# Inverse row transform with real and imaginary modes in one product, two input buffers for the pixels, and the modes turned in two released steps

## The chip, the cores and the metric

The kernel runs on one core of a Trainium2 chip. TensorE (matrix products and transposes), VectorE (DVE), ScalarE (ACT) and GpSimd (POOL) each work through a stream of their own; the DMAs are issued from SyncE's queue (SP) and ScalarE's queue. The streams meet only through semaphores, which the kernel sets by hand. The metric is the time on the device of one execution in microseconds: a median of 1998.39 us over three runs before the change. Everything is fp32.

## The reference, cut to what matters

64 images of 64 x 64 pixels with 3 values per pixel go through a lift to 32 channels and four spectral layers. What follows them (two more pointwise layers, a state-space block of 16 states, a gated feed-forward block, two layer norms) is not touched.

```
x = coords @ fc0_w + fc0_b                                  # 3 -> 32 channels
for sw, cw, cb in four layers:
    x_ft = rfft2(x, norm='ortho')[:, :, :20, :20]           # 20 x 20 modes are kept
    out  = einsum('bixy,ioxy->boxy', x_ft, sw)              # mixes the channels, mode by mode
    x1   = irfft2(out padded to 64 x 33, norm='ortho')
    x2   = einsum('bchw,oc->bohw', x, cw) + cb              # 1x1 convolution of the pixels
    x    = gelu(x1 + x2)
```

## The kernel before

The transforms are products with small cosine and sine tables (`tabs`, filled by `dft_tables`). A layer has three phases. **Mixing** (`pe_mix`) multiplies all modes by the layer's weights; its code is straight. **Front** (`pe_front`, `dve_front`, `act_front`, `cut_modes`, `load_conv`) goes from modes to new pixels, one pair of images at a time: 32 pairs (`PAIRS`) in each of the four layers, 128 in all. **Back** (`pe_back` and its partners) goes from pixels to the next layer's modes in 16 rounds (`QUADS`) of two pairs; the last layer has the pointwise head (`pe_head`) in its place. The pixels (1 MB a pair) lie in DRAM in `xt_scratch`: the front loads a pair for the convolution and stores the new pair.

The change is in the front. For pair i, TensorE runs in this order:

1. `pe_inverse_w` (128 matmuls): the inverse transform along w. The stationary operand is a slice of `yt` of 40 rows (20 modes, real and imaginary parts interleaved) by 32 columns, the moving operand a 40 x 64 table. The real and the imaginary part of the result are two products (`r`), with two tables, in two strips of 32 output partitions.
2. `pe_conv` (16 matmuls of 512 columns): the 1x1 convolution of the loaded pixels `xt_in` into the four banks of `ps_p`.
3. `pe_turn_modes` (10 transposes) for pair i+1: the modes in `t_in` are turned into the first two banks of `ps_q`. It may start when VectorE has emptied these banks.
4. `pe_inverse_h` in two phases (64 matmuls): the inverse transform along h, added onto the convolution in `ps_p`. Phase 0 waits for all four copies of the inverse-w result.

GpSimd's `cut_modes` copies the modes of the next pair into `t_in`, one copy, once the transposes of the pair before have read it. VectorE copies three quarters of the inverse-w result to `z_px` (`inverse_w_out`) and then half of the turned modes to `yt` (`modes_out`); ScalarE copies the other quarter and the other half, runs the four GELUs of the pair (`act_pixels`) and issues the store. SyncE's `load_conv` has one buffer `xt_in`: the load of pair i waits on `pe_cv` until the convolution of pair i-1 has been done. `settle` puts one increment on TensorE behind the waits. TensorE's loop has one pair in its body; ScalarE's has two, with two store buffers.

In the profile every product is two PE records (fp32) and every transpose one. All products have line 120, so they are told apart by their operands: `ps_q<-tabs,yt` is inverse w, `ps_p<-z_buf,conv_w` the convolution, `ps_p<-tabs,z_buf` inverse h, `ps_q<-tabs,t_in` the transposes. An operand such as 64\*64 is rows x columns of the weights.

Of the kernel before, what the change touches and what calls it, by code (L numbers as in the profile page):

```python
# [8 lines left out]
ALU = mybir.AluOpType  # L9
# [21 lines left out]
def build_kernel(nc, t, out):  # L31
    with ExitStack() as ctx:
# [6 lines left out]
        def sem(name):  # L39
# [28 lines left out]
            "pe_waited", "consts_in", "zeroed", "bias_scaled", "raw_in", "f0_in",  # L68
            "x_pack0", "x_pack1", "x_pack2", "x_pack3", "pe_x", "x_dve", "x_act", "x_stored", "x_loaded",
# [4 lines left out]
            "xt_store0", "xt_store1", "xt_load", "xb_load0", "xb_load1", "pe_cv",  # L74
# [23 lines left out]
        xt_in = z_buf[:, 2048:4096]  # L98
# [3 lines left out]
        yt = yt_buf[:, 0:1024]  # L102
# [165 lines left out]
        def spread_weights(pool, l):  # L268
# [6 lines left out]
            pool.wait_ge(s["t_in_ready"], TURNS * l)  # L275
# [59 lines left out]
        def cut_modes(pool, l, i, image):  # L335

            if first(i):
                pool.wait_ge(s["c_dve"], MIX_DVE * (l + 1))
                pool.wait_ge(s["c_act"], MIX_ACT * (l + 1))
            reached(pool, "pe_s3", TURNS * l + i)  # L340
            dst = t_in[:, 0:640].rearrange("p (k b m) -> p k b m", b=2, m=64)[:, :, :, 0:40]
            src = modes_s[:, :, :, image].rearrange("p k m b -> p k b m")
            nc.gpsimd.tensor_copy(dst, src).then_inc(s["t_in_ready"], 1)  # L343

        def pe_turn_modes(pe, l, i):

            pe.wait_ge(s["t_in_ready"], TURNS * l + i + 1)
            if first(i):
                pe.wait_ge(s["c_dve"], MIX_DVE * (l + 1))
                pe.wait_ge(s["c_act"], MIX_ACT * (l + 1))  # L350
            else:
                pe.wait_ge(s["z_dve"], 2 * PAIRS * l + 2 * i - 1)
            settle(pe)
            for k in range(KXI):
                for r in range(2):
                    rows = slice(64 * r, 64 * r + 64)
                    last = pe.transpose(SLOT[0][r][:, 64 * k:64 * k + 64], t_in[rows, 128 * k:128 * k + 128],  # L357
                                        ident[rows, rows])
            last.then_inc(s["pe_s3"], 1)

        def modes_out(eng, copy, done, l, i, b):

            eng.wait_ge(s["pe_s3"], TURNS * l + i + 1)
            for e in range(2):
                src = ps_q[64 * b:64 * b + 40, 0:1024].rearrange("p (r x o) -> p o r x", r=2, o=CH)
                dst = yt[64 * e:64 * e + 40, 512 * b:512 * b + 512].rearrange("p (o x) -> p o x", x=32)
                last = copy(dst[:, :, 0:KEPT].rearrange("p o (r x) -> p o r x", r=2),  # L367
                            src[:, 16 * e:16 * e + 16, :, 0:KEPT // 2])
            last.then_inc(done, 1)

        def pe_inverse_w(pe, l, i):
# [4 lines left out]
            for half in range(2):  # L376
                for o in range(8):
                    for e in range(2):
                        for b in range(2):
                            for r in range(2):  # L380
# [13 lines left out]
        def pe_conv(pe, l, i):  # L394

            pe.wait_ge(s["x_ready"], X0 + 128 * l + 4 * i)
            if l:
                pe.wait_ge(s["xt_load"], 16 * (PAIRS * (l - 1) + i + 1))
            else:
                pe.wait_ge(s["x_loaded"], 64 * (i + 1))  # L400
            settle(pe)
            for a in range(4):
                for to in range(4):
                    rows = slice(32 * a, 32 * a + (CH if l else 3))
                    last = mm(pe, P_BANK[a][32 * to:32 * to + 32, :], conv_w[rows, CH * l:CH * l + CH],
                              xt_in[rows, 512 * to:512 * to + 512], start=True, stop=False)
# [1060 lines left out]
```

## Time and profile before

| | |
|---|---|
| median of 3 runs | 1998.39 us (1997.62 to 2003.63) |
| the profiled execution, its time / its span | 1993.58 us / 1990.8 us |
| busy in the span | PE 89%, VectorE 48%, ScalarE 47%, GpSimd 16% |
| mean granted TensorE clock | 0.949 of full speed |
| fronts of the four layers, first to last turn | 82 to 295, 476 to 694, 876 to 1095, 1278 to 1496 us |

A row of the timeline merges equal instructions in a row on one engine: start, length, engine, line, operation, operands, count, and in brackets how long the engine had been idle and what released it. PE and VectorE overlap, so what bounds a stretch is read from who waits, not from who is busy.

### The profile page before, as it was taken

The page shows a single profiled execution, that of the slowest core. Times are in us where ns is not written, and L with a number is a line of the kernel's source. Part 1 is how long each engine was busy: PE and PEld are TensorE (multiplying, and loading weights), DVE is VectorE, ACT ScalarE, POOL GpSimd, SP SyncE. Part 2 cuts the span into 40 slices and gives each one's busy share as a digit, 9 for nine tenths or more (in the row PEclk, how much of TensorE's full clock was granted, in tenths as well). Part 3 has the DMA queues.
Part 4 walks back from the last instruction along what each step waited for, and adds up shares of the span by engine and source line. Part 5 has one row for each costly group of instructions (what it writes and reads, how often), then busy time and mean ns, then how long its engine had stood idle before and what let it go on. Part 6 is the DMA issues. An engine that isn't in the chain of part 4 may idle for free.

```text
span 1990.8 us, 180898 instructions
## 1 busy us (share of the span) xinstructions
PE 1769.2 (89%) x84186; PEld 1376.9 (69%) x84186; DVE 962.1 (48%) x1445; ACT 944.4 (47%) x1668; POOL 322.6 (16%) x265
## 2 busy tenths in 40 slices
PE   5899998998999989989999799899999996677595
PEld 5687878997777789977777799777774553233242
DVE  2444443554444435544444355544441004999758
ACT  2355553453555534445555344455557887233322
POOL 6011124000111230001112400011110000354200
PEclk8899997999999979989999699999999998999898
DMA  5544455665888855658888565388886551000000
GB/s 110 116 171 183 168 195 215 237 230 158 316 310 313 321 213 227 240 150 316 308 316 313 192 248 228 154 305 314 314 313 242 213 213 64 0 0 0 0 0 21
DMA packets 92561, 395.62 MB, mean 199 GB/s; under 512 B 29777, under 2 KB 46289, under 8 KB 46545
## 3 DMA queue, kind: packets, MB, share of 16 engines
q1 hardware_dynamic: 74064, 260.43, 38.5%
q10 hardware_dynamic: 18432, 134.23, 16.5%
q8 instruction: 54, 0.88, 0.2%
q14 instruction: 11, 0.08, 0.0%
HBM read 256.21 MB, written 138.41 MB: 198 GB/s over the span
## 4 chain that ended last, share of the span: by engine, by line
PE 65%; DMA 16%; DVE 11%; issue 6%; ACT 1%; SPq 0%; POOL 0%; DVEq 0%; POOLq 0%; ACTq 0%
PE ps_p L120 27%; PE ps_q L120 26%; DMA z_buf<-xt_scratch 14%; DVE z_buf L945 4%; PE ps_q L515 3%; PE ps_p L515 3%; DVE px_buf L942 2%; DMA px_buf<-xt_scratch 2%; PE ps_q L357 2%; PE ps_p L857 1%; PE ps_p L819 1%; PE ps_q L149 1%; DVE px_buf L1006 0%; DMA xt_scratch<-px_buf 0%; DVE px_buf L996 0%
## 5 line engine op out<-in xcount | busy, mean ns | idle before, releaser
L391 DVE COPY z_buf<-ps_q 128x512 f32<-128x512 f32 x384 | 248.9, 688 | 349.1 <-PE ps_q L120 349.1
L120 PE MATMUL ps_q<-tabs,yt 40*32 40x64 f32 x32768 | 354.2, 228 | 26.6 <-issue 7.0
L120 PEld LDWEIGHTS ps_q<-tabs,yt 40*32 40x32 f32 x32768 | 335.9, 106 | 41.5 <-issue 41.2
L343 POOL COPY t_in<-modes 128x400 f32 (+1 forms) x132 | 119.0, 901 | 1230.0 <-PE ps_q L357 729.9
L458 ACT ACTIVATE px_buf<-ps_p 128x512 f32<-128x512 f32 x512 | 264.3, 603 | 95.1 <-PE ps_p L120 95.1
L120 PE MATMUL ps_p<-tabs,z_buf 64*64 64x64 f32 x16384 | 271.9, 221 | 0.0
L120 PEld LDWEIGHTS ps_p<-tabs,z_buf 64*64 64x64 f32 x16384 | 254.3, 136 | 8.8
L367 DVE COPY yt<-ps_q 40x320 f32<-40x320 f32 x264 | 127.5, 483 | 152.3 <-PE ps_q L357 150.5
L367 ACT COPY yt<-ps_q 40x320 f32<-40x320 f32 x264 | 111.3, 422 | 169.6 <-PE ps_q L357 168.0
L120 PE MATMUL ps_p<-z_buf,conv_w 32*32 32x512 f32 (+1 forms) x4096 | 151.0, 612 | 21.5 <-DMA z_buf<-xt_scratch 19.1
L391 ACT COPY z_buf<-ps_q 128x512 f32<-128x512 f32 x128 | 74.9, 585 | 176.0 <-PE ps_q L120 176.0
L120 PE MATMUL ps_p<-tabs,px_buf 64*64 64x40 f32 (+1 forms) x8448 | 145.4, 234 | 7.6 <-issue 7.6
L120 PEld LDWEIGHTS ps_p<-tabs,px_buf 64*64 64x64 f32 (+1 forms) x8448 | 139.9, 144 | 9.4 <-issue 9.3
L357 PEld LDWEIGHTS ps_q<-tabs,t_in 64*128 64x128 f32 x1320 | 52.1, 140 | 119.0 <-issue 119.0
L120 PE MATMUL ps_q<-tabs,h_w 64*64 64x40 f32 x7680 | 125.0, 228 | 7.8 <-issue 7.8
L120 PEld LDWEIGHTS ps_q<-tabs,h_w 64*64 64x64 f32 x7680 | 118.9, 137 | 11.6 <-issue 8.2
L120 PE MATMUL ps_q<-tabs,px_buf 64*64 64x40 f32 x4608 | 85.1, 236 | 14.0 <-issue 6.2
L120 PE MATMUL ps_q<-px_buf,fc 128*32 128x128 f32 (+1 forms) x1536 | 93.9, 391 | 2.9 <-ACT px_buf L458 1.9
L120 PEld LDWEIGHTS ps_q<-tabs,px_buf 64*64 64x64 f32 x4608 | 80.6, 145 | 18.4 <-issue 18.4
L1161 POOL TENSOR_TENSOR px_buf<-px_buf 128x1024 f32<-128x1024 f32 x32 | 76.5, 2392 | 89.5 <-DVE z_buf L945 89.3
L571 DVE COPY h_w<-ps_p 128x480 f32<-128x480 f32 x96 | 55.2, 575 | 62.2 <-PE ps_p L120 62.2
L1102 ACT ACTIVATE px_buf<-px_buf,w_raw 128x1008 f32<-128x1008 f32 x32 | 36.4, 1137 | 100.8 <-DVE px_buf L950 91.7
(209 smaller groups left out, 2198.2 us busy)
## 6 DMA issues: line engine op xcount, KB each, us to landing
px_buf<-xt_scratch SPq DMA_DIRECT2D x134, 1024.0 KB, 5.0
xt_scratch<-px_buf ACTq DMA_DIRECT2D x128, 1024.0 KB, 4.4
z_buf<-xt_scratch SPq DMA_DIRECT2D x96, 1024.0 KB, 5.1
w_raw<-in_sw SPq DMA_DIRECT2D x16, 400.0 KB, 10.3
px_buf<-in_x SPq DMA_DIRECT2D x4, 768.0 KB, 8.8
z_buf<-xr_scratch SPq DMA_DIRECT2D x128, 24.0 KB
xr_scratch<-z_buf SPq DMA_DIRECT2D x2, 768.0 KB, 7.9
xr_scratch<-g_b SPq DMA_DIRECT2D x2, 768.0 KB, 8.9
```

The costliest lines, as they stand in the source:

```text
L120: return pe.matmul(*a, skip_group_check=True, **k)
L343: nc.gpsimd.tensor_copy(dst, src).then_inc(s["t_in_ready"], 1)
L357: last = pe.transpose(SLOT[0][r][:, 64 * k:64 * k + 64], t_in[rows, 128 * k:128 * k + 128], ident[rows, rows])
L367: last = copy(dst[:, :, 0:KEPT].rearrange("p o (r x) -> p o r x", r=2), src[:, 16 * e:16 * e + 16, :, 0:KEPT // 2])
L391: return copy(z_px.rearrange("p (w o) -> p w o", o=CH)[:, :, c:c + 8], SLOT[half][e].rearrange("p (w o) -> p w o", o=8))
L458: nc.scalar.activation(xt_new[p][:, 512 * bank:512 * bank + 512], P_BANK[bank], ACT.Gelu).then_inc(s["x_ready"], 1)
L515: last = pe.transpose(dst, xt_b[p][rows, c:c + 128], ident[rows, rows])
L571: return copy(a_w[e].rearrange("p (m c) -> p m c", c=CH)[:, :, c0:c0 + cs], SLOT[n % 4][e][:, 0:40 * cs].rearrange("p (c m) -> p m c", m=40))
L942: V.tensor_tensor(scan_in[:, r], du[:, r], src[:, :], ALU.mult).then_inc(s["bu_done"], 1)
L945: V.tensor_tensor_scan(scan_h[:, r], decay[:, r], scan_in[:, r], 0.0, ALU.mult, ALU.add).then_inc(s["scan_done"], 1)
L1102: A.activation(dst, src, ACT.Exp, scale=now[:, 0:1]).then_inc(s["decay_ready"], 1)
L1161: nc.gpsimd.tensor_tensor(y_t[:, r], y_t[:, r], hc[:, r], ALU.add).then_inc(s["y_added"], 1)
```

## The change

- `pe_inverse_w`: real and imaginary parts come out of one product of 40 output columns with one table of 64 rows: 64 matmuls instead of 128. For this `yt` holds, beside the turned modes (real part, imaginary part), a second set (imaginary part, minus real part).
- `cut_modes`: four GpSimd instructions in place of one: real part, imaginary part, imaginary part again, and minus the real part, the last behind a wait for the first.
- `pe_turn_modes`: twenty transposes in two sets of ten (`v` = 0, 1), each with its own waits and its own release `pe_s3`. Set 1 goes to the third and fourth bank of `ps_q` and waits for VectorE's third copy and ScalarE's copy.
- `modes_out`: four copies an engine and pair in place of two, each set behind its own release.
- `pe_inverse_h`: 40 rows in place of 64.
- `load_conv`: two buffers, the second in the space of `px_buf` that the back phase uses. The load of pair i waits for the convolution of pair i-2; the load of pair 1 of a layer waits for the end of the mixing.
- TensorE's and SyncE's front loops have two pairs in their bodies and run 16 times a layer instead of 32.

```
-        xt_in = z_buf[:, 2048:4096]
+        xt_in = (z_buf[:, 2048:4096], w_blk[:, 8192:10240])
 def cut_modes(pool, l, i, image):
-            reached(pool, "pe_s3", TURNS * l + i)
-            nc.gpsimd.tensor_copy(dst, src).then_inc(s["t_in_ready"], 1)
+            reached(pool, "pe_s3", 2 * (TURNS * l + i))
+            for r in range(2):
+                nc.gpsimd.tensor_copy(turned[:, 0, :, :, r], src[:, :, :, r]).then_inc(s["t_in_ready"], 1)
+            nc.gpsimd.tensor_copy(turned[:, 1, :, :, 0], src[:, :, :, 1]).then_inc(s["t_in_ready"], 1)
+            pool.wait_ge(s["t_in_ready"], 4 * (TURNS * l + i) + 1)
+            pool.sem_inc(s["pool_waited"], 1)
+            nc.gpsimd.tensor_scalar(turned[:, 1, :, :, 1], turned[:, 0, :, :, 0], -1.0, None, ALU.mult).then_inc(
+                s["t_in_ready"], 1)
 def pe_turn_modes(pe, l, i):
+            for v in range(2):
...
+                    pe.wait_ge(s["z_dve"], 2 * PAIRS * l + 2 * i - 1 + v)
+                    if v:
+                        pe.wait_ge(s["z_act"], PAIRS * l + i)
+                settle(pe)
...
+                last.then_inc(s["pe_s3"], 1)
 def pe_inverse_w(pe, l, i):
-                            for r in range(2):
-                                to, c = 64 * b + 32 * r, 512 * b + 32 * (8 * half + o)
-                                last = mm(pe, SLOT[half][e][to:to + 32, o:o + 505:8],
-                                          yt[64 * e:64 * e + 40, c:c + 32],
-                                          g_w[(l + 1) % 2][64 * e:64 * e + 40, 64 * r:64 * r + 64], start=True, stop=True)
+                            c = 640 * b + 40 * (8 * half + o)
+                            last = mm(pe, SLOT[half][e][64 * b:64 * b + 40, o:o + 505:8], yt[64 * e:64 * e + 64, c:c + 40],
+                                      g_w[(l + 1) % 2][64 * e:64 * e + 64, 0:64], start=True, stop=True)
 def load_conv(sp, l, q, p):
+            if first(q) and p:
+                sp.wait_ge(s["pe_c"], NMIX * (l + 1))
+            else:
+                reached(sp, "pe_cv", PAIRS * l + (0 if first(q) else i - 1))
```

TensorE's front loop of a layer after the first, before the change (one pair of images; the third row is inverse w, `ISA` and `REGISTER_ALU` are instructions on registers):

```order
L432 UNCONDITIONAL_BRANCH
L432 ISA
L120 MATMUL ps_q<-tabs,yt 32x64 x128
L396 ISA
L398 ISA
L120 MATMUL ps_p<-z_buf,conv_w 32x512 x16
L347 REGISTER_ALU
L352 ISA
L357 MATMUL ps_q<-tabs,t_in 128x64 x10
L412 ISA
L413 REGISTER_ALU
```

The same place after the change; the first pair of the body up to its inverse h:

```order
L440 UNCONDITIONAL_BRANCH
L440 ISA
L120 MATMUL ps_q<-tabs,yt 40x64 x64
L404 ISA
L406 ISA
L120 MATMUL ps_p<-z_buf,conv_w 32x512 x16
L353 ISA
L359 ISA
L366 MATMUL ps_q<-tabs,t_in 128x64 x10
L359 REGISTER_ALU
L361 REGISTER_ALU
L366 MATMUL ps_q<-tabs,t_in 128x64 x10
```

Inverse w has half as many products of 40 instead of 32 columns, the turn has twenty transposes, and the body goes on with a second pair before it branches back.

GpSimd in its front loop, what was there and what is there now:

```order
-L343 COPY t_in<-modes 128x10x40
-L1264 REGISTER_ALU
-L1264 COMPARE_AND_BRANCH
...
+L344 COPY t_in<-modes 128x10x20
+L344 ISA
+L344 COPY t_in<-modes 128x10x20
+L345 COPY t_in<-modes 128x10x20
+L346 ISA
+L348 TENSOR_SCALAR t_in<-t_in 128x10x20
```

One copy of 40 columns became three copies and one product of 20, the last behind a wait.

## Rows read from the trace of the kernel before

**Rows 1.** Timeline, one pair without DMA wait (layer 1), from its inverse w on.

```profile
616.40 2.73 PE L120 MATMUL ps_q<-tabs,yt 40*32 40x64 f32 x256
617.91 1.94 DVE L391 COPY z_buf<-ps_q 128x512 f32<-128x512 f32 x3 [2.68 <-PE ps_q L120]
...
619.12 1.15 PE L120 MATMUL ps_p<-z_buf,conv_w 32*32 32x512 f32 x32
619.16 0.58 ACT L391 COPY z_buf<-ps_q 128x512 f32<-128x512 f32 x1 [1.24 <-PE ps_q L120]
...
620.21 0.52 PE L357 MATMUL ps_q<-tabs,t_in 64*128 64x64 f32 x10
...
620.66 2.10 PE L120 MATMUL ps_p<-tabs,z_buf 64*64 64x64 f32 x128
620.77 0.86 ACT L367 COPY yt<-ps_q 40x320 f32<-40x320 f32 x2 [1.02 <-PE ps_q L357]
620.77 0.98 DVE L367 COPY yt<-ps_q 40x320 f32<-40x320 f32 x2 [0.91 <-PE ps_q L357]
620.90 0.90 POOL L343 COPY t_in<-modes 128x400 f32 x1 [5.61 <-PE ps_q L357]
622.35 2.06 ACT L458 ACTIVATE px_buf<-ps_p 128x512 f32<-128x512 f32 x4 [0.73 <-PE ps_p L120]
...
622.94 2.73 PE L120 MATMUL ps_q<-tabs,yt 40*32 40x64 f32 x256 [0.18 <-issue]
```

**Rows 2.** Who waited for whom (engine, line <- releaser: us in total, times, longest).

```profile
PE ps_p L120 <- DMA z_buf<-xt_scratch: 19.1, 53, 1.1
```

**Rows 3.** Fronts of layers 0, 1: length, five engines busy, PEclk, DMA share, GB/s.

```profile
120.00:280.00 160.00, 156.24 (x10513) 128.66 (x10502) 70.68 (x123) 86.59 (x174) 22.54 (x25) 1.00 0.45 174
520.00:680.00 160.00, 152.12 (x10224) 125.03 (x10218) 69.78 (x120) 83.84 (x168) 21.67 (x24) 1.00 0.84 312
```

**Rows 4.** The page's costliest groups: busy us, mean ns of one | idle before.

```profile
L120 PE MATMUL ps_q<-tabs,yt 40*32 40x64 f32 x32768 | 354.2, 228 | 26.6 <-issue 7.0
...
L120 PE MATMUL ps_p<-tabs,z_buf 64*64 64x64 f32 x16384 | 271.9, 221 | 0.0
```

**Rows 5.** GpSimd's groups by shape (busy, mean ns | idle before).

```profile
L343 POOL COPY t_in<-modes 128x400 f32 x124 | 111.9, 902 | 707.4 <-PE ps_q L357 707.4
L1161 POOL TENSOR_TENSOR px_buf<-px_buf 128x1024 f32<-128x1024 f32 x32 | 76.5, 2392 | 89.5 <-DVE z_buf L945 89.3 <-POOL px_buf L1161 0.2
```

**Rows 6.** Timeline, start of layer 1's front.

```profile
475.44 0.86 POOL L343 COPY t_in<-modes 128x400 f32<-128x400 f32 x1 [151.85 <-DVE modes L323]
...
476.45 0.52 PE L357 MATMUL ps_q<-tabs,t_in 64*128 64x64 f32 x10 [1.85 <-POOL t_in L343]
...
477.01 0.98 DVE L367 COPY yt<-ps_q 40x320 f32<-40x320 f32 x2 [1.68 <-PE ps_q L357]
...
478.13 2.63 PE L120 MATMUL ps_q<-tabs,yt 40*32 40x64 f32 x189 [1.16 <-DVE yt L367]
...
482.10 1.28 PE L120 MATMUL ps_q<-tabs,yt 40*32 40x64 f32 x67 [1.34 <-issue]
...
483.30 2.01 PE L120 MATMUL ps_p<-z_buf,conv_w 32*32 32x512 f32 x32
...
485.24 0.50 PEld L357 LDWEIGHTS ps_q<-tabs,t_in 64*128 64x128 f32 x10 [1.66 <-issue]
...
492.94 0.39 PEld L357 LDWEIGHTS ps_q<-tabs,t_in 64*128 64x128 f32 x10 [0.84 <-issue]
```

**Rows 7.** Timeline, end of layer 1's front.

```profile
687.84 29.14 SPq L620 DMA_DIRECT2D px_buf<-xt_scratch  x6
...
700.85 1.97 PE L515 MATMUL ps_p<-tabs,px_buf 64*128 64x64 f32 x32 [1.47 <-DMA px_buf<-xt_scratch]
```

**Rows 8.** Critical chain inside the back phase: start, length, work.

```profile
740.26 2.47 PE ps_q L120 x160
```

**Rows 9.** The DMA queues from 464 to 500 us.

```profile
q8 instruction: 6, 0.10, 1.2%
```

**Rows 10.** All DMA queues from 340 to 460 us, in the back phase.

```profile
q1 hardware_dynamic: 6139, 29.20, 67.3%
```

More of the change, by code:

```diff
@@ L101, in build_kernel @@
         a_w = (h_w[:, 0:1280], h_w[:, 1280:2560])
-        yt = yt_buf[:, 0:1024]
+        yt = yt_buf[:, 0:1280]
         g_fc = (w_blk[:, 8192:12288], g_b[:, :])
@@ L274, in spread_weights @@
             pool.wait_ge(s["raw_in"], 64 * (l + 1))
[L275 removed]
+            pool.wait_ge(s["t_in_ready"], 4 * TURNS * l)
             for j in range(4):
@@ L339, in cut_modes @@
                 pool.wait_ge(s["c_act"], MIX_ACT * (l + 1))
-            reached(pool, "pe_s3", TURNS * l + i)
-            dst = t_in[:, 0:640].rearrange("p (k b m) -> p k b m", b=2, m=64)[:, :, :, 0:40]
-            src = modes_s[:, :, :, image].rearrange("p k m b -> p k b m")
-            nc.gpsimd.tensor_copy(dst, src).then_inc(s["t_in_ready"], 1)
-        def pe_turn_modes(pe, l, i):
[L347 to L354, printed above, removed]
-                for r in range(2):
[L356 to L359, printed above, removed]
@@ L361, in modes_out @@
-        def modes_out(eng, copy, done, l, i, b):
[L363 to L368, printed above, removed]
+            reached(pool, "pe_s3", 2 * (TURNS * l + i))
@@ new lines, in cut_modes @@
+            pool.sem_inc(s["pool_waited"], 1)
+            nc.gpsimd.tensor_scalar(turned[:, 1, :, :, 1], turned[:, 0, :, :, 0], -1.0, None, ALU.mult).then_inc(
+                s["t_in_ready"], 1)
+        def pe_turn_modes(pe, l, i):
+            pe.wait_ge(s["t_in_ready"], 4 * (TURNS * l + i + 1))
+            for v in range(2):
+                if first(i):
+                    pe.wait_ge(s["c_dve"], MIX_DVE * (l + 1))
+                    pe.wait_ge(s["c_act"], MIX_ACT * (l + 1))
+                else:
[3 more added lines that the diff above has]
+                settle(pe)
+                for k in range(KXI):
+                    for r in range(2):
+                        rows, c = slice(64 * r, 64 * r + 64), 640 * v + 128 * k
+                        last = pe.transpose(SLOT[v][r][:, 64 * k:64 * k + 64], t_in[rows, c:c + 128],
+                                            ident[rows, rows])
+                last.then_inc(s["pe_s3"], 1)
@@ new lines, in modes_out @@
+        def modes_out(eng, copy, done, l, i, b):
+            for v in range(2):
+                eng.wait_ge(s["pe_s3"], 2 * (TURNS * l + i) + v + 1)
+                src = ps_q[64 * b:64 * b + 64, 1024 * v:1024 * v + 1024].rearrange("p (r x o) -> p o r x", r=2, o=CH)
+                for e in range(2):
+                    dst = yt[64 * e:64 * e + 64, 640 * b:640 * b + 640].rearrange("p (o v x) -> p o v x", v=2, x=KEPT)
+                    last = copy(dst[:, :, v].rearrange("p o (r x) -> p o r x", r=2),
+                                src[:, 16 * e:16 * e + 16, :, 0:KEPT // 2])
@@ L392, in inverse_w_out, with pe_conv @@
                         SLOT[half][e].rearrange("p (w o) -> p w o", o=8))
-        def pe_conv(pe, l, i):
-            pe.wait_ge(s["x_ready"], X0 + 128 * l + 4 * i)
+        def pe_conv(pe, l, q, p):
+            pe.wait_ge(s["x_ready"], X0 + 128 * l + 8 * q + 4 * p)
             if l:
-                pe.wait_ge(s["xt_load"], 16 * (PAIRS * (l - 1) + i + 1))
+                pe.wait_ge(s[f"xt_load{p}"], 16 * (QUADS * (l - 1) + q + 1))
             else:
-                pe.wait_ge(s["x_loaded"], 64 * (i + 1))
+                pe.wait_ge(s[f"x_loaded{p}"], 64 * (q + 1))
             settle(pe)
@@ L405, in pe_conv @@
                     last = mm(pe, P_BANK[a][32 * to:32 * to + 32, :], conv_w[rows, CH * l:CH * l + CH],
-                              xt_in[rows, 512 * to:512 * to + 512], start=True, stop=False)
+                              xt_in[p][rows, 512 * to:512 * to + 512], start=True, stop=False)
             last.then_inc(s["pe_cv"], 1)
@@ L431, in pe_front @@
             pe_turn_modes(pe, l, 0)
-            with pe.Fori(0, PAIRS) as i:
-                pe_inverse_w(pe, l, i)
-                pe_conv(pe, l, i)
-                pe_turn_modes(pe, l, i + 1)
-                pe_inverse_h(pe, l, i, 0)
-                pe_inverse_h(pe, l, i, 1)
+            with pe.Fori(0, QUADS) as q:
+                for p in range(2):
+                    i = 2 * q + p
+                    pe_inverse_w(pe, l, i)
+                    pe_conv(pe, l, q, p)
+                    pe_turn_modes(pe, l, i + 1)
+                    pe_inverse_h(pe, l, i, 0)
+                    pe_inverse_h(pe, l, i, 1)
         def dve_front(dve, l):
@@ L1229, in _ @@
             for l in range(4):
-                load_conv(sp, l, 0)
+                load_conv(sp, l, 0, 0)
                 if l < LAST:
@@ L1234, in _ @@
                     load_tail(sp)
-                with sp.Fori(1, PAIRS) as i:
-                    load_conv(sp, l, i)
+                load_conv(sp, l, 0, 1)
+                with sp.Fori(1, QUADS) as q:
+                    for p in range(2):
+                        load_conv(sp, l, q, p)
                 if l < LAST:
```

35 lines of the change are left out of this document (18 added, 17 removed).

## The prediction, made before the changed kernel ran

> **What bounds the kernel now.** I read the timeline of a pair in the front first, then the waits, then the stretches of two fronts, and last the beginnings and ends of a front.
>
> In a pair without a DMA wait [rows 1] TensorE is never without work for longer than 0.2 us. Inverse w starts at 616.40, the convolution at 619.12, the turn at 620.21, inverse h at 620.66, the next inverse w at 622.94: segments of 2.72, 1.09, 0.45 and 2.28 us, a period of 6.54 us. All others wait for it: VectorE before its copies to `z_buf` for 2.68 us and before those to `yt` for 0.91, ScalarE 1.24, 1.02 and 0.73, GpSimd 5.61. So a microsecond taken from TensorE counts until one of these waits is used up; of work added to the others nothing counts until then. One wait stands ahead of TensorE: the load of the convolution's pixels, 53 times, 19.1 us in all [rows 2]. The two stretches of 160 us agree [rows 3] (the busy times are those of PE, PEld, VectorE, ScalarE and GpSimd): a pair has 256 + 32 + 10 + 128 = 426 PE records, so 10513 records are 24.7 pairs of 6.48 us in layer 0 (small loads), and 10224 are 24.0 pairs of 6.67 us in layer 1. The 0.19 us between them times 96 pairs is 18 us. The other phases aren't touched.
>
> **Inverse w.** 256 records end 2.73 us after the first start [rows 1]; one lasts 228 ns [rows 4], so (2.73 - 0.23) / 255 = 9.8 ns from start to start. The new product has 64 rows and 40 columns of weights and 64 moving columns. Nearest is inverse h: 64 x 64 weights, 64 moving columns, two halves of the rows and two of the columns in turn. Its 128 records end after 2.10 us at 221 ns each: 1.88 / 127 = 14.8 ns. The new inverse w has 128 records as well: 1.88 instead of 2.50 us, -0.62 us. Bounds: at the old 9.8 ns a record, 1.25 us less; if only the rounds over the array count (next paragraph), nothing. I take inverse h, which has the same tiles.
>
> The rows put 32 old rounds (256 records on 8 tiles of 64 x 32) at 2.50 us and 32 rounds of inverse h (4 tiles of 64 x 64) at 1.88 us. The Trainium skill, TensorEngine Tiling (Array Packing), "Available Configurations", gives 8 independent tiles for 64 x 32 and 4 for 64 x 64, so half the products on half the tiles are the same 32 rounds: by that rule the change gains nothing here (rival B). The trace disagrees in so far as equally many rounds take less with four tiles.
>
> **The second ten transposes.** Ten take 0.52 us from first start to last end [rows 1]; less one latency of 0.22 that is 33 ns each. The second set directly behind the first adds 10 x 0.034 = 0.34 us; with the whole segment of 0.45 it would be 0.45. Its wait is for VectorE's third copy, which ends at 617.91 + 1.94 = 619.85 in the row, 0.36 us ahead of the first turn, and for ScalarE's (619.74): both are there. I take 0.36.
>
> **The loop.** TensorE's end of inverse h and its next inverse w are 0.18 us apart ("issue"), at the branch back. Every second pair loses the branch: -0.09 us a pair (bounds 0 and -0.09). Inverse h with 40 rows: nothing, since it is the columns that are streamed (the 40-row inverse w was not quicker than its columns either).
>
> **What the others then have to do, and their cover.** The new period is 6.54 - 0.62 + 0.36 - 0.09 = 6.19 us.
> - VectorE: four copies of 0.49 in place of two. Set 0 starts as the first ten transposes end, set 1 follows it without a gap: 1.96 us after the end of set 0. TensorE needs them after 0.36 of set 1 and 2.2 of inverse h, about 2.4 us later, and a copy's release takes 0.14 (478.13 - 477.99 in [rows 6]). Spare: 0.3 us.
> - VectorE's three copies of inverse w end 617.91 + 1.94 - 616.40 = 3.45 us after its start; half an inverse w earlier by 0.31 makes 3.14. Set 1 wants them at 2.10 + 1.09 + 0.36 = 3.55. Spare: 0.3 to 0.4.
> - ScalarE: four copies are 1.72 us, the GELUs can start 622.35 - 620.77 + 0.36 = 1.94 us after the end of set 0, end 2.06 later, and the next convolution wants them some 0.6 us after that.
> - GpSimd: 400 elements are 902 ns, a tensor_tensor of 1024 is 2392 [rows 5], both 2.3 ns an element. Four instructions of 200: 4 x 0.46 = 1.8 us, with the wait 2.1 (bounds 1.8, and 3.6 if an instruction takes 0.9 whatever its length). It was idle for 5.61. Covered.
> - SyncE: the load of pair i now has two periods less a convolution, about 11 us, and landed in 5.1 to 5.6. In the order of its queue the second load of a layer stands behind the weights' loads, which wait for nothing but the spreading of this layer's weights, done before its mixing. Traffic rises with the pace: a share of 0.84 at 6.67 us is 0.90 at 6.19. I leave 3 of the 19.1 us of waits, so -16 us.
>
> In the steady part of a front (30 pairs in each of 4 layers) -0.35 x 120 = -42 us.
>
> **Start of a front.** Between mixing and inverse w lies a chain that nothing covers [rows 6]: one GpSimd copy (0.86), the turn, two VectorE copies (0.98). It grows by 1.2 us (GpSimd) and 1.0 us (two more copies). The first two pairs take 492.94 - 476.45 = 16.5 us instead of 13, with idle "issue" of 1.34 us inside the first inverse w and low clock. The code of the second pair is now new there too (616 weight loads and matmuls more to bring in), while the first pair has 256 fewer of them: I take +3 us a layer (bounds 0 and +6), +12 us in all, and count no gain in these two pairs.
>
> **End of a front.** TensorE waits 1.47 us for the first loads of the back phase, issued at 687.84 behind the last load of the front [rows 7]. They are now issued one pair earlier: -1.3 us in each of three layers, -4 in all (0 if the code behind is late as well).
>
> **Sum.** -42 - 16 + 12 - 4 = -50 us. The profiled execution took 1993.58 us (its span 1990.8), 4.8 below the median shown; 1993.6 - 50 = 1943.6, at the median's level 1948 us.
>
> **Rivals.**
> - **A. Half the gain:** a cover of 0.3 us is used up, most likely VectorE's second set of copies ahead of inverse w, or the DMAs at 0.90. Overrun by 0.15 to 0.3 us in 120 pairs it costs 18 to 36 us: 1966 to 1984 us. For it: the spare times are small and the copies now write 64 partitions. Against: all rows of other engines wait first.
> - **B. The product is worth its rounds:** inverse w stays 2.5 us. Then +0.27 x 120 = +32, -16, +12, -4 = +24 us: 2022 us. Against it stands inverse h at 1.88 us.
> - **C. Slower through the code of the longer loop.** TensorE's back phase loops over 128 + 80 products (4 records each, a weight load and a matmul in two passes) and 64 transposes (2): 960. One of its runs of 160 products' records takes 2.47 us without a break [rows 8], and while its rounds ran no queue for instructions appears at all, only q1 [rows 10]; where new code is entered there were 6 transfers of 16 KB [rows 9]. So 960 stay where they are. The front's body grows from 852 to 1232, beyond what the trace has shown to stay (426 x 2, and 616 x 2). If it does not, the 60 returns of the loop cost at least one break of the 1.34 us in [rows 6], +80 us, and if most of its blocks must come again three of them, +240 us. With the -50 of the forecast that is 2028 to 2188 us, and 2100 with two. It decides as soon as one block must be brought again each time.
>
> The Trainium skill, Runtime: NRT & Kernel Launch, "Instruction fetch mechanics", gives TensorE room for 2048 instructions in blocks of 256: by that, 1232 stay and C does not happen. The same section says that a taken branch outside a window of two blocks stalls for a fetch; by this the back phase's 960 would fetch on every round, and with the trace's empty queue it doesn't hold for TensorE.
>
> **Chances.** Forecast 0.67, A 0.15, B 0.05, C 0.08, and 0.05 that gain and loss cancel. A measurement of this kernel can tell 0.3% (6 us) from no change. Faster: 0.67 + 0.15 and a little of the last, 0.83; same 0.04; slower 0.13. The range reaches from all favourable bounds of the small terms (-0.45 a pair and starts at no cost: 1930) to the far end of A, 1984.
>
> **What would show it.** Right: 64 x 40 weights in a group of 16384 records with about 1.9 + 0.2 us a pair, 2640 transposes, a median period near 6.2 us in all four layers, no wait on `xt_scratch` loads beyond 3 us, GpSimd's wait at 3.5 us or more a pair. Wrong: inverse w still 2.7 us (B); idle "issue" at every second pair and transfers on q8 while a front runs (C); TensorE waiting on VectorE's `yt` copies at inverse w, or on `z_buf` copies at the second set (A).

## The result and the profile after

The changed kernel takes 1915.68 us (median of 4 runs, 1910.89 to 1928.05) against 1998.01 for the kernel before on the same chip (4 runs): 0.9593 times as much (95% interval 0.9552 to 0.9633). It is faster, by more than the range of the prediction allowed (1930 to 1984, likeliest 1948). The profiled executions are 1916.59 and 1993.58 us (spans 1914.8 and 1990.8): 77.0 us less where 50 were forecast. How far off that is depends on the kernel before, whose median moved more from job to job than the changed kernel's did: two later jobs have 1988.29 and 1919.14 us (0.9662), and 1976.55 and 1919.54 us (0.9716), so 69 and 57 us less.

Two pairs of layer 1 after the change (the answer to [rows 1]; start, length, engine, line, operation, tiles, records, idle time before and its releaser):

```profile
572.88 2.00 PE L120 MATMUL ps_q<-tabs,yt 64*40 64x64 f32 x128
574.04 1.89 DVE L399 COPY z_buf<-ps_q 128x512 f32<-128x512 f32 x3 [1.64 <-PE ps_q L120]
...
574.80 1.15 PE L120 MATMUL ps_p<-z_buf,conv_w 32*32 32x512 f32 x32
...
575.88 0.85 PE L366 MATMUL ps_q<-tabs,t_in 64*128 64x64 f32 x20
...
576.45 1.98 DVE L377 COPY yt<-ps_q 64x320 f32<-64x320 f32 x4 [0.53 <-PE ps_q L366]
...
576.66 2.10 PE L120 MATMUL ps_p<-tabs,z_buf 40*64 40x64 f32 x128
576.90 1.02 POOL L344 COPY t_in<-modes 128x200 f32 x2 [3.85 <-PE ps_q L366]
...
578.36 2.07 ACT L468 ACTIVATE px_buf<-ps_p 128x512 f32<-128x512 f32 x4 [0.19 <-PE ps_p L120]
...
578.58 1.99 PE L120 MATMUL ps_q<-tabs,yt 64*40 64x64 f32 x128
...
584.67 1.54 PE L120 MATMUL ps_q<-tabs,yt 64*40 64x64 f32 x94
```

The first pair takes 578.58 - 572.88 = 5.70 us, the second, which ends with the branch back, 584.67 - 578.58 = 6.09. Inverse w is 128 records in 2.00 us (256 in 2.73 before), the turn's 20 are 0.85 (0.52), inverse h is as long as it was. In the first pair inverse w follows inverse h without any idle time; VectorE's copies to `yt` end at 578.43, 0.15 us ahead of it. A copy's release took 0.14 us in the prediction's reading of [rows 6]; so this cover is used up, but not overdrawn. ScalarE now waits 0.19 us before its GELUs (0.73 before), GpSimd still 3.85.

The same by stretches of both fronts, against [rows 3] (length; busy of PE, PEld, VectorE, ScalarE, GpSimd; granted clock, DMA share, GB/s):

```profile
120.00:280.00 160.00, 157.96 (x8379) 129.29 (x8372) 103.11 (x189) 117.82 (x245) 59.56 (x110) 1.00 0.54 196
500.00:640.00 140.00, 138.07 (x7354) 113.21 (x7360) 90.52 (x168) 103.05 (x214) 52.24 (x96) 1.00 0.97 355
```

A pair has 128 + 32 + 20 + 128 = 308 records now: 5.88 us in layer 0, 5.86 in layer 1. The difference of 0.19 between the two layers is gone, although the DMAs in layer 1 went from a share of 0.84 to 0.97. Of waits for the loads no row is left (19.1 us in [rows 2]); what TensorE waits for in a front is this (us, times, longest):

```profile
PE ps_q L366 <- POOL t_in L348: 12.7, 4, 3.4
PE ps_q L120 <- DVE yt L377: 7.2, 4, 1.8
```

Both are the start of a front, four times each: 12.7 / 4 = 3.2 us for GpSimd and 1.8 for VectorE (7.6 / 4 = 1.9 and 4.7 / 4 = 1.2 before). The costliest groups answer to [rows 4] and [rows 5], the last line to [rows 9] for the whole span:

```profile
L344 POOL COPY t_in<-modes 128x200 f32 (+1 forms) x264 | 134.3, 541 | 988.5 <-PE ps_q L366 506.9
...
L120 PE MATMUL ps_q<-tabs,yt 64*40 64x64 f32 x16384 | 268.7, 222 | 27.2 <-issue 12.2
...
L348 POOL TENSOR_SCALAR t_in<-t_in 128x200 f32<-128x200 f32 x132 | 94.3, 715 | 0.1
```

```profile
q8 instruction: 61, 1.00, 0.2%
```

**Where the 76 us of the span went.** In TensorE's records I took the first start of each turn. From the first to the last turn of a front it was 213.0, 217.3, 218.8 and 217.9 us, and is 196.1, 200.5, 199.2 and 199.6: -71.6 us. Everything outside is -4.5, and that can't be told from scatter: the stretches between two fronts lie between 175 and 186 us in all kernels of this study (181.0, 182.3, 183.3 before), and scatter by some us between two executions of the same one (181.2, 177.4, 179.3 here; 179.6, 182.1, 180.5 in a second execution). Inside, the first three pairs of the four fronts grew from 93.4 to 110.0 us (+16.7), and the other 116 pairs shrank by 88.2, 0.76 each. Their parts, as the mean over pairs 4 to 32, in us from first record to first record:

```
                          inverse w to  convolution  turn to    inverse h to    pair
                          convolution   to turn      inverse h  next inverse w
before, layer 0           2.74          1.08         0.45       2.24            6.52
before, layer 1           2.91          1.08         0.45       2.24            6.70
after, layer 0            1.96          1.08         0.77       2.09            5.90
after, layer 1            1.96          1.08         0.78       2.08            5.90
before, loads left out    2.65          1.07         0.46       2.23            6.41   (e9)
after, loads left out     1.93          1.08         0.83       2.24            6.07   (e8, layer 1; one pair in the loop)
```

The start of layer 1's front, against [rows 6]:

```profile
461.49 0.97 POOL L344 COPY t_in<-modes 128x200 f32<-128x200 f32 x2 [148.21 <-DVE modes L323]
...
462.89 0.70 POOL L348 TENSOR_SCALAR t_in<-t_in 128x200 f32<-128x200 f32 x1
...
463.74 0.83 PE L366 MATMUL ps_q<-tabs,t_in 64*128 64x64 f32 x20 [3.12 <-POOL t_in L348]
...
466.43 3.65 PE L120 MATMUL ps_q<-tabs,yt 64*40 64x64 f32 x128 [1.85 <-DVE yt L377]
```

```profile
474.45 0.74 PE L120 MATMUL ps_q<-tabs,yt 64*40 64x64 f32 x40
478.74 2.59 PE L120 MATMUL ps_q<-tabs,yt 64*40 64x64 f32 x88 [3.55 <-issue]
...
488.04 0.58 PE L120 MATMUL ps_p<-tabs,z_buf 40*64 40x64 f32 x18 [2.96 <-issue]
488.69 3.48 PE L120 MATMUL ps_q<-tabs,yt 64*40 64x64 f32 x128
```

GpSimd's start to the turn is 2.25 us (1.01), the turn to inverse w 2.69 (1.68): the chain grew by 1.24 and 1.01, as forecast. Then the first pass over the code stops twice, in the second pair's inverse w for 3.55 us and in its inverse h for 2.96; before there was one stop of 1.34. One transfer of 16 KB on the queue of instructions begins within each of the two stops, at 476.4 and at 485.7 us. The inverse w at 466.43 and 488.69 take 3.65 and 3.48 us instead of 2.0: the granted clock is at the lower of its two levels (1.2 GHz) in such a stretch, 0.50 in this row (0.56 from 488.6 to 492.3 us), whose columns are those of the two above:

```profile
465.00:471.00 6.00, 4.57 (x160) 3.74 (x160) 3.23 (x6) 1.59 (x4) 1.88 (x4) 0.50 0.01 3
```

### The profile page after: what moved, and what is told of

Its sections match the earlier page's. It is cut to its first block, busy times and chain, and to the rows that moved or that the text cites. A ratio compares the mean times of both kernels' runs of the same rounds, so it can differ in the third digit from the quotient of the medians.

```text
span 1914.8 us, 152102 instructions
## 1 busy us (share of the span) xinstructions
PE 1698.5 (89%) x69122; PEld 1317.9 (69%) x69122; DVE 1082.3 (57%) x1709; ACT 1055.7 (55%) x1932; POOL 491.0 (26%) x661
## 4 chain that ended last, share of the span: by engine, by line
PE 77%; DVE 11%; issue 6%; DMA 2%; ACT 2%; POOL 0%; DVEq 0%; SPq 0%; POOLq 0%; ACTq 0%
PE ps_p L120 33%; PE ps_q L120 29%; PE ps_q L366 5%; DVE z_buf L959 4%; PE ps_q L529 3%; PE ps_p L529 3%; DMA xt_scratch<-px_buf 2%; DVE px_buf L956 2%; PE ps_p L871 1%; PE ps_p L833 1%; ACT px_buf L468 1%; PE ps_q L149 1%; DVE px_buf L1020 1%; DVE yt L377 0%; DVE px_buf L1010 0%
## 5 line engine op out<-in xcount | busy, mean ns | idle before, releaser
L344 POOL COPY t_in<-modes 128x200 f32 (+1 forms) x264 | 134.3, 541 | 988.5 <-PE ps_q L366 506.9
L377 DVE COPY yt<-ps_q 64x320 f32<-64x320 f32 x528 | 255.1, 483 | 96.0 <-PE ps_q L366 90.5
L120 PE MATMUL ps_q<-tabs,yt 64*40 64x64 f32 x16384 | 268.7, 222 | 27.2 <-issue 12.2
L120 PE MATMUL ps_p<-tabs,z_buf 40*64 40x64 f32 x16384 | 272.4, 221 | 9.8 <-issue 9.8
L377 ACT COPY yt<-ps_q 64x320 f32<-64x320 f32 x528 | 222.6, 422 | 103.8 <-PE ps_q L366 99.3
L120 PEld LDWEIGHTS ps_q<-tabs,yt 64*40 64x40 f32 x16384 | 252.4, 117 | 34.5 <-issue 34.5
L120 PEld LDWEIGHTS ps_p<-tabs,z_buf 40*64 40x64 f32 x16384 | 254.0, 135 | 19.1 <-issue 10.4
L366 PEld LDWEIGHTS ps_q<-tabs,t_in 64*128 64x128 f32 x2640 | 95.9, 140 | 123.0 <-issue 123.0
L366 PE MATMUL ps_q<-tabs,t_in 64*128 64x64 f32 x2640 | 113.9, 230 | 12.7 <-POOL t_in L348 12.7
L120 PE MATMUL ps_q<-px_buf,fc 128*32 128x128 f32 (+1 forms) x1536 | 93.4, 391 | 3.2 <-ACT px_buf L468 2.2
L348 POOL TENSOR_SCALAR t_in<-t_in 128x200 f32<-128x200 f32 x132 | 94.3, 715 | 0.1
```

Of the source, the lines that this page charges most:

```text
L120: return pe.matmul(*a, skip_group_check=True, **k)
L344: nc.gpsimd.tensor_copy(turned[:, 0, :, :, r], src[:, :, :, r]).then_inc(s["t_in_ready"], 1)
L348: nc.gpsimd.tensor_scalar(turned[:, 1, :, :, 1], turned[:, 0, :, :, 0], -1.0, None, ALU.mult).then_inc(s["t_in_ready"], 1)
L366: last = pe.transpose(SLOT[v][r][:, 64 * k:64 * k + 64], t_in[rows, c:c + 128], ident[rows, rows])
L377: last = copy(dst[:, :, v].rearrange("p o (r x) -> p o r x", r=2), src[:, 16 * e:16 * e + 16, :, 0:KEPT // 2])
```

## Experiments

All times are medians; a ratio is to the kernel before in the same job. That one took 1976.6 to 1998.0 us in the four jobs (1976.7 and 1988.3 in two jobs on one chip), the changed kernel 1915.7, 1919.1 and 1919.5: times of different jobs aren't subtracted below, and what lies inside a front is read from the traces. The kernel before has one trace, of an execution of 1993.58 us.

**Products alone, products with a longer loop, loop and buffers alone.** e1 has the new products, copies and releases, but one pair in the loops and one input buffer:

```
-        xt_in = (z_buf[:, 2048:4096], w_blk[:, 8192:10240])
+        xt_in = z_buf[:, 2048:4096]
...
-            with pe.Fori(0, QUADS) as q:
+            with pe.Fori(0, PAIRS) as i:
```

> The changed kernel with its new products, copies and sets of transposes, but one load buffer and one pair in TensorE's and SyncE's loops, as before the change. Theory 1 (the load is a cycle: convolution, issue, landing, convolution, 1.3 + 5.2 + 0.2 = 6.7 us, and the quicker pair only waits longer for it): layer 0, whose loads are small, has a period of 6.02 us, layers 1 to 3 stay at 6.6 to 6.8, the wait of the convolution for the load grows from 19 us to some 60 us, and the time is 1975 to 1990 us. Theory 2 (the load costs the 0.2 us a pair that it did before): 6.2 us in layers 1 to 3 and 1945 us. By both the stalls on new code at the front's start shrink to those of before, since the body has 616 instructions.

Measured: 1993.99 us, ratio 1.0080 (1.0051 to 1.0109). TensorE's waits in e1:

```profile
PE ps_p L120 <- DMA z_buf<-xt_scratch: 43.9, 88, 1.5
...
PE ps_p L120 <- DMA z_buf<-xr_scratch: 18.5, 27, 1.2
```

That is 0.8% slower than the kernel before, and 4 us above the range of theory 1. The fronts take 869.4 us, as in the trace before (867.0), with pairs of 6.86 us (mean from turn to turn) in layer 0 and 6.60 to 6.67 in the others; where the 17 us between the two medians lie is open, since the kernel before has no trace in this job. A single buffer closes a cycle: the convolution releases it, the load runs, the next convolution starts. The cycle is no shorter for shorter products, so their gain turns into waits; without the loads the same kernel has pairs of 6.0 to 6.1 us (e8 below). I had not expected it of layer 0, whose loads are small: its cycle of 6.9 us is the longer one.

e3 keeps the two pairs of the loop and gives both the same buffer:

```
-        xt_in = (z_buf[:, 2048:4096], w_blk[:, 8192:10240])
+        xt_in = (z_buf[:, 2048:4096], z_buf[:, 2048:4096])
```

> The changed kernel with both load buffers in the same place, the load of pair i behind the convolution of pair i-1. Theory 1 (load cycle of 6.7 us): layers 1 to 3 go from 5.9 to 6.6 to 6.8 us a pair, +70 to +80 us, about 1990 us, and layer 0 stays at 5.77 and 6.02. Theory 2 (0.2 us a pair, as the waits were before): +18 us, 1935 us.

Measured: 2017.71 us, ratio 1.0222 (1.0193 to 1.0251), against 0.9714 of e4 in the same job, which is as fast as the changed kernel (below). With the new products in place, the second buffer is worth 5%. Theory 1 had 1990 us: layer 0, which it left at its pace, went to 6.93 us a pair as well. Against e1, in the same job, the second pair in the loop costs e3 24 us; 22 of them lie in the first three pairs of the fronts (below). In e3's waits:

```profile
PE ps_p L120 <- DMA z_buf<-xt_scratch: 58.6, 87, 1.8
```

e2 does the opposite: the old products, 40 x 32, with two pairs in the loop and two buffers. TensorE's loop body is then 2 x 852 = 1704 instructions instead of 1232.

```
-            with pe.Fori(0, PAIRS) as i:
-                pe_inverse_w(pe, l, i)
+            with pe.Fori(0, QUADS) as q:
+                for p in range(2):
+                    pe_inverse_w(pe, l, 2 * q + p)
```

> The kernel before with the two load buffers and the loops of two pairs alone; products, transposes and copies as before. Theory 1 (segments add up): every second pair loses its branch, 6.51 becomes 6.5 and 6.2 in turn (a mean of 6.35), the waits for loads go (19 us), each front's start grows since the body is 1704 instructions that come in at about 3.5 us per 256; together 1960 to 1985 us. Rival (what stays on the engine ends between 1248 and 1704 instructions): each of the 60 returns pays a transfer, above 2060 us.

Measured: 3115.92 us, ratio 1.5757 (1.5674 to 1.5841). The queue of instructions over the span, TensorE's longest wait, and a stretch of layer 1's front:

```profile
q8 instruction: 509, 8.34, 1.2%
```

```profile
PE ps_q L120 <- issue: 688.1, 259, 7.2
```

```profile
909.84 2.52 PE L120 MATMUL ps_p<-tabs,z_buf 64*64 64x64 f32 x128
918.29 0.46 PE L120 MATMUL ps_q<-tabs,yt 40*32 40x64 f32 x13 [5.92 <-issue]
920.99 2.04 PE L120 MATMUL ps_q<-tabs,yt 40*32 40x64 f32 x128 [2.25 <-issue]
924.46 1.92 PE L120 MATMUL ps_q<-tabs,yt 40*32 40x64 f32 x115 [1.43 <-issue]
```

That is rival C: 509 transfers of 16 KB instead of 61, (509 - 61) / 60 = 7.5 for each return of the loop on the mean. They aren't spread evenly. The queue of instructions in layer 1 (860 to 1300 us) and in layer 2 (1560 to 1850), and layer 1's row, with the columns of [rows 3]:

```profile
q8 instruction: 111, 1.82, 1.9%
q8 instruction: 36, 0.59, 0.9%
860.00:1300.00 440.00, 263.55 (x10644) 184.54 (x10650) 73.63 (x125) 87.32 (x175) 22.04 (x25) 0.62 0.33 123
```

In layers 0, 1 and 3 every round but the first brings nine, and takes 33 to 37 us; in layer 2 the same body brings 0, 2 or 7, and a round takes 20.5 us. So 1704 instructions lie so near the limit that they stay in some rounds of one layer; what decides it no run shows. The time isn't all stops: the mean granted clock was 0.62 in this stretch of layer 1, and 0.743 over the span (0.949 before), so the products between the stops ran slower too. The three stops in this inverse w alone are 5.92 + 2.25 + 1.43 = 9.6 us. So the loop over two pairs can be had only with the new inverse w, which is shorter by 256 instructions a pair. Where the limit lies was asked with e10: the changed kernel with the second half of each inverse w computed twice, a body of 1504.

```
-            for half in range(2):
+            for n, half in enumerate((0, 1, 1)):
```

> The changed kernel with inverse w's second half computed twice (32 products more a pair), so that TensorE's loop of two pairs has 1504 instructions, between the 1248 that stay and the 1704 that did not. The work itself is 0.45 us a pair. Theory 1 (the limit lies near 2048 less what is fetched ahead, and 1504 still stay): pairs of 6.2 and 6.5 us, 61 + a few transfers of instructions, 1975 to 1985 us. Theory 2 (the limit is nearer 1280, the next multiple of a block above 1248): every return pays, pairs of 9 us and more, above 2300 us, hundreds of transfers.

Measured: 2023.29 us, ratio 1.0235 (1.0199 to 1.0271). A pair of layer 1, and the queue over the span:

```profile
574.48 2.89 PE L120 MATMUL ps_q<-tabs,yt 64*40 64x64 f32 x192
...
579.17 2.10 PE L120 MATMUL ps_p<-tabs,z_buf 40*64 40x64 f32 x128
581.08 2.88 PE L120 MATMUL ps_q<-tabs,yt 64*40 64x64 f32 x192
```

```profile
q8 instruction: 65, 1.06, 0.2%
```

From 540 to 700 us, in layer 1's loop, the kernel has no transfer of instructions and no stop: 1504 instructions stay in every round, 1704 don't. There are four transfers more than in the changed kernel, and the first three pairs of the fronts take 131.4 us instead of 112.5. Most of the time above the changed kernel is work: 64 more records of 14 ns in each of 128 pairs are 0.9 us a pair (I had reckoned 0.45), and 0.84 were measured. The Trainium skill, Runtime: NRT & Kernel Launch, "Instruction fetch mechanics", gives TensorE room for 2048 instructions. These two runs disagree with that as a limit for a loop: by that figure 1704 would have stayed. It speaks of blocks of 256, by which the body is 1704 / 256 = 6.7 blocks; the nine transfers of a round are more than that, and no run shows why.

**What sets the rate of the new product.** e4 gives inverse w 64 columns of weights instead of 40 and inverse h 64 rows instead of 40; the added ones only meet data that nobody reads.

```
-                            last = mm(pe, SLOT[half][e][64 * b:64 * b + 40, o:o + 505:8], yt[64 * e:64 * e + 64, c:c + 40],
+                            last = mm(pe, SLOT[half][e][64 * b:64 * b + 64, o:o + 505:8], yt_buf[64 * e:64 * e + 64, c:c + 64],
```

> The changed kernel with inverse w's weights widened to 64 columns (the 24 more are not used) and inverse h back at 64 rows. Theory 1 (a record of a 64 x 64 tile goes by its weight columns): inverse w goes from 14.0 to 14.8 ns a record, its segment from 1.95 to 2.05 us, +0.10 us a pair, +13 us; inverse h doesn't change. Theory 2 (columns of the weights don't matter, the 14.8 had another cause in inverse h): 1916 us as the changed kernel. Theory 3 (rows count in inverse h): its 2.10 us grow.

Measured: 1917.76 us, ratio 0.9714 (0.9683 to 0.9746). In layer 1:

```profile
571.72 2.05 PE L120 MATMUL ps_q<-tabs,yt 64*64 64x64 f32 x128
...
575.57 2.10 PE L120 MATMUL ps_p<-tabs,z_buf 64*64 64x64 f32 x128
```

From the first to the last of its 128 records inverse w takes 1.88 us, like inverse h, where it took 1.78 with 40 columns: 14.8 and 14.0 ns a record. Inverse h with 64 rows stays at 1.88. So the columns of weights count a little and the rows don't. But a pair grew by 0.055 us only (116 pairs by 6.4), not by 0.10: the convolution starts 0.15 us after the last record of inverse w, where that was 0.18 on the mean with 40 columns. That is too little to be seen in the time.

**The release in two steps.** e6 lets the turn wait for all copies of inverse w at once and releases its twenty transposes together.

```
-                last.then_inc(s["pe_s3"], 1)
+            last.then_inc(s["pe_s3"], 2)
```

> The changed kernel with the two sets of ten transposes behind one common wait (VectorE's third and ScalarE's copy) and released together behind the twentieth. VectorE's four copies then start 0.34 us later. Theory 1 (the spare time of 0.3 us ahead of inverse w is just used up, but not where the branch gives 0.3 us more): the pair without a branch grows by 0.1 to 0.25 us, the one with it stays, +8 to +16 us. Theory 2 (there was spare time for both): same time within 0.3%.

Measured: 1958.03 us, ratio 0.9855 (0.9828 to 0.9881); the changed kernel in the same job 0.9662. A pair of e6:

```profile
575.08 0.59 ACT L399 COPY z_buf<-ps_q 128x512 f32<-128x512 f32 x1 [0.95 <-PE ps_q L120]
...
575.81 0.84 PE L366 MATMUL ps_q<-tabs,t_in 64*128 64x64 f32 x20 [0.28 <-ACT z_buf L399]
...
576.69 1.98 DVE L377 COPY yt<-ps_q 64x320 f32<-64x320 f32 x4 [1.18 <-PE ps_q L366]
...
578.81 2.00 PE L120 MATMUL ps_q<-tabs,yt 64*40 64x64 f32 x128
```

Neither of my theories had the size. The release costs twice: the turn starts 0.28 us late here (0.20 to 0.30 on the mean of a layer), behind ScalarE's copy, and VectorE's copies to `yt`, which begin only after all twenty transposes, end at 578.67, so that inverse w starts 2.23 us after inverse h instead of 1.92 even where no branch lies between. Together 0.37 us a pair and 39 us of the 69 that the change brings in this job: half of it hangs on the two steps. This is rival A, made on purpose.

> The changed kernel once more, on the chip of the three runs beside it, as their yardstick. Expected: 0.96 of the kernel before, periods of 5.77 and 6.02 us in turn.

The changed kernel again: 1919.14 us, 0.9662 (0.9634 to 0.9689).

**The products where no load is waited for.** e9 is the kernel before and e8 is e1, both with the loads of all pairs but the first of a layer left out.

```
-            with sp.Fori(1, PAIRS) as i:
-                load_conv(sp, l, i)
```

> The kernel before with the same loads left out. Theory 1: 6.50 to 6.52 us a pair in all four layers, 19 us below the kernel before. With the run beside it it prices the new products and the second set of transposes where no load is waited for: 6.51 - 6.02 = 0.49 us a pair, 60 us, less 2 us a front for the longer chain ahead of the first inverse w.

Measured: 1949.17 us, ratio 0.9822 (0.9791 to 0.9853); pairs of 6.41 us in all four layers:

```profile
571.75 2.72 PE L120 MATMUL ps_q<-tabs,yt 40*32 40x64 f32 x256
...
575.93 2.10 PE L120 MATMUL ps_p<-tabs,z_buf 64*64 64x64 f32 x128
578.16 2.72 PE L120 MATMUL ps_q<-tabs,yt 40*32 40x64 f32 x256
```

> New products, one pair in the loops, and the convolution's pixels loaded only for the first pair of a layer, so 31 of 32 loads and their waits are left out. Theory 1 (TensorE's segments and the branch alone set the pace): 6.02 us a pair in all four layers, on every pair, 0.12 us a pair above the changed kernel's mean of 5.90, and a shorter start since the body is 616 instructions: 1905 to 1925 us. Rival (another engine is as near as the load was): above 6.2 us a pair.

Measured: 1912.43 us, ratio 0.9629 (0.9600 to 0.9658); pairs of 6.01, 6.07, 6.12 and 6.06 us. The products with all that goes with them are worth 0.35 us a pair, and one pair in the loop without loads is as fast as the change with them. I had expected 6.50 for e9. Against the kernel before it has 6.52 - 6.41 = 0.11 us a pair less in layer 0 and 0.29 in layer 1: 0.24 on the mean over the layers, 28 us in 116 pairs, more than the 19.1 that [rows 2] name. Not all of it is waiting for loads. From inverse w to the convolution the kernel before never takes less than 2.72 us, even where the load has long landed, and e9 always 2.65: the convolution starts 0.21 and 0.15 us behind the last record. With the loads e9 also lost one of TensorE's register instructions at that place, the one that works out the number of the load to wait for. That it is the cause of the 0.07 us, 8 us in all, isn't shown; what the kernel before takes beyond 2.72 us adds up to 19.2 us in pairs 4 to 32, as much as [rows 2] name.

What a second buffer alone would bring the old products was not run (a loop of one pair with two buffers). e9 puts a bound to it: 1.8%, since it has no loads at all.

**What the second pair in the loop costs and brings.** e11 is the changed kernel and c3 is e8 again, on one chip, so that only the loop's length differs between them.

> The changed kernel with the pixels loaded only for the first two pairs of a layer. Theory 1 (two buffers hide the loads wholly): the same pairs of 5.77 and 6.02 us and the same time as the changed kernel within 0.3%. Against the one-pair loop without loads it prices the body of two: -0.1 us a pair in the steady part and about +6 us at each front's start. Rival (the denser traffic costs the changed kernel something): 10 us or more below it.

> The one-pair loop with the new products and no loads once more, on the same chip as the two-pair loop without loads: within 0.5% of it, since -0.1 us a pair (-13 us) and the longer starts (+24 us) nearly cancel; the two-pair loop some 10 us above it.

> The changed kernel as the yardstick of the run beside it: 0.96 of the kernel before.

Measured: e11 1905.10 us, 0.9642 (0.9618 to 0.9666); c3 1910.33, 0.9666 (0.9643 to 0.9689); the changed kernel in the same job 1919.54, 0.9716 (0.9690 to 0.9741). Between e11 and c3 the intervals overlap: in the steady part the longer loop gains about 0.17 us a pair, -20 us, and it gives back 3.5 us a front at the starts, where I had expected it to lose more than it gains. The first three pairs show the cost of the new code in every comparison: summed over the four fronts, they take 93.4 us in the kernel before, 93.2 in e1, 88.1 in e8 and 90.2 in c3 (one pair in the loop), but 115.1 in e3, 110.0 in the changed kernel and 104.2 in e11 (two pairs). The loads themselves cost the changed kernel 14 us against e11, as my rival had it, though the pairs behind the third are as long within 1.6 us in all (685.2 and 683.6). The fronts differ by 10 us, of which 8 lie in the first three pairs (112.5 and 104.2), where loads and transfers of code run side by side; no run takes these two apart. That stays open.

## Why the prediction was too careful

The steps held in direction; the sizes of most were off, those of the steady part all the same way. The list compares them with the one trace of the kernel before.

- **Inverse w, -0.62 a pair.** Measured -0.76 where no load is waited for: from its start to the convolution's 2.72 us became 1.96. Its records are 0.73 of it (from the first to the last 2.51 us became 1.78), and 0.03 is the gap behind them. I took inverse h's 14.8 ns a record for the new product, and it runs at 14.0, since it has 40 columns of weights where inverse h has 64 (e4 puts it back to 14.8). 0.14 x 116 is 16 us. The rate is only 6 us of them: in e4, at the rate that I took, inverse w to convolution is 2.02 us, -0.70, since the gap behind the last record is 0.15 us where it was 0.21 before. That gap I had taken as unchanged. Rival B, that the product is worth only its rounds, fell: by the Trainium skill, TensorEngine Tiling (Array Packing), "Available Configurations", 8 tiles of 64 x 32 and 4 of 64 x 64 make equally many rounds here, and the trace disagrees with reading a time out of that count (2.51 us against 1.88 in e4 for the same 32 rounds).
- **The second ten transposes, +0.36.** Measured +0.32 to +0.34, 3 us less in all. The wait between the two sets costs at most 0.03 us a pair (turn to inverse h is 0.77 to 0.80 us, and 0.77 in e6, which has no such wait), and e6 shows what it would cost without the two steps.
- **The branch, -0.09 a pair.** Measured -0.16: the pair with the branch has 2.24 us from inverse h to the next inverse w, the other 1.92, 0.32 less. I took the idle time at the branch, 0.18 us, for its whole price. The first records of the next inverse w also overlap the end of inverse h when nothing stands between (578.58 against 576.66 + 2.10 = 578.76), and that overlap is lost with the idle time. 0.07 x 116 is 8 us.
- **The waits for loads, -16.** Measured -19: all 19.1 us of the row are gone, where I had left 3 of them. The covers that I named held, but VectorE's has 0.15 us ahead of inverse w, of which the release takes 0.14: of the 0.3 us that I had named as spare nothing is left. The overlap that makes a pair without a branch shorter (the item above) uses most of it up.
- **The start, +12.** Measured +16.7 in the first three pairs and +1.24 x 4 ahead of them in GpSimd, 22 us. The chain (1.24 and 1.01 a layer) came as worked out. Of my 3 us a layer they leave 0.8 for the second pair's code, beside the gain that I didn't count in these pairs. But the code stops TensorE for 6.5 us in layer 1, where it was 1.34, and the mean granted clock of these pairs is lower there (0.77 from 463 to 493 us, 0.86 from 476 to 500 before). That the second pair's code is the cause e1 and e3 show: 93.2 and 115.1 us.
- **The end, -4.** The wait for the back phase's first loads is gone, as the step said:

```profile
669.12 1.84 PE L529 MATMUL ps_q<-tabs,px_buf 64*128 64x64 f32 x32 [1.99 <-ACT px_buf L468]
...
680.53 1.74 PE L120 MATMUL ps_p<-tabs,px_buf 64*64 64x40 f32 x57 [4.34 <-issue]
```

  Against [rows 7] the 1.47 us are gone. The transposes' wait for ScalarE was there before too (5.6 us in three layers, 7.2 now), and code is late further on (4.34 us; a transfer of instructions begins in this stop, at 678.2 us). Of the 4 us nothing can be told in the scatter of the stretches between the fronts.

The step that failed is the size of the steady part: -0.35 x 120 - 16 = -58 us were forecast, and 116 pairs brought -88. The list above explains the 30 between them: 16 for inverse w, 8 for the branch, 3 for the loads and 3 for the transposes. The start took 10 us more back than forecast. These are the figures of one pair of traces; by the medians of the two later jobs the whole gain was 69 and 57 us, the last of them close to the 50 forecast, and part of what the first job shows beyond it belongs to the kernel before's slower executions there. Where in the kernel before that time lies no trace shows.

The lower end of the range was also added up wrongly: its own terms are -54 - 16 + 0 - 4 = -74 us, which is 1924 and not 1930; the measured time lies below both. The range failed for a plain reason: its lower end had -0.45 a pair and the loads' waits at no more than their row, though the trace had a bound on the rate of 9.8 ns for the narrow tile. Between 9.8 ns at 32 columns and 14.8 at 64 I took the end as the value and left nothing of the way between them in the range; the shorter gap behind the last record and the overlap at the branch stood in no term at all.

Rival C is a mechanism of this chip that did not decide here: at 1232 instructions it didn't come, at 1704 it cost 3115.92 - 1976.71 = 1139 us, almost five times the 240 that I gave it at the far end. That price had three stops a return and left out the clock, which fell to 0.62 of full speed in layer 1 of e2.

## What to carry to other kernels

Before a product is made shorter, look for a cycle beside it that doesn't shrink with it: here a single input buffer took the whole gain of the new product (e1, 0.8% slower than before), and product and second buffer together gave 3 to 4%. The second buffer alone could have given the old products 1.8% at most (e9). Count the instructions of a loop body before it is unrolled, and look at the queue of instructions after: a body of 1504 ran without a transfer once it was in, one of 1704 brought code again in most rounds. When one engine's work grows in two equal sets, release each set by itself; that was half of the gain here (e6).

## What the runs showed of the hardware

- TensorE, fp32, 64 rows and 64 moving columns: 14.0 ns from record to record with 40 columns of weights and 14.8 with 64 (e4); with 40 rows instead of 64 no difference.
- A loop of 1504 TensorE instructions stays where it is (e10). One of 1704 brought nine transfers of 16 KB on each return in three layers, and 0, 2 or 7 in the fourth (e2). The first pass over new code stopped TensorE for up to 3.55 us at a time in layer 1's front, and for 4.34 us behind it.
- Where stops broke up TensorE's work, its granted clock was lower: 0.62 over 440 us of e2, against 1.00 in the fronts before and after.
- The branch back costs TensorE 0.32 us between two groups of products (2.24 against 1.92 us from inverse h to inverse w), of which the trace before shows 0.18 as idle.
- The DMAs moved 355 GB/s at a share of 0.97 for 140 us and no engine waited for them, since each load had two periods of time (e3 takes the second away and has 58.6 us of waits); with one period they made 44 us of waits in layers 1 to 3 at 0.83 (e1).
- GpSimd's copies of 200 elements a partition take 541 ns and its products 715, where 400 elements took 902 in one copy: nearer to a fixed price of about 180 ns and 1.8 ns an element (estimated from the two copies) than to the 2.3 ns an element that I had used.
